# A selective-scan kernel: the sum over the states accumulated in PSUM by fp32 transposes instead of products with the identity

**Profiler page.** One profiled execution on the slowest core, in us unless ns is written; L12 is line 12 of the kernel. 1 busy time (PEld: TensorE's weight loads), 2 busy tenths in 40 slices (PEclk: granted clock), 3 DMA queues, 4 the chain that ended last, 5 costly groups with the idle time before them and its releaser, 6 DMA issues. The chain is left out here.

```text
span 477.5 us, 8965 instructions
## 1 busy us (share of the span) xinstructions
PE 380.8 (80%) x2247; PEld 269.6 (56%) x2248; DVE 294.0 (62%) x835; ACT 253.4 (53%) x597; POOL 250.6 (52%) x249
## 2 busy tenths in 40 slices
PE   2989659999990499598888888887999399999930
PEld 2746659999990233132222222266468299899930
DVE  6768114444441777989999999988581134344413
ACT  5453326655560668756676666757442065466510
POOL 3478715545543202667777777730777334455534
PEclk9989969999996599879999999997699799999985
DMA  7612724687734000000000000000114636767617
GB/s 231 202 52 74 241 56 118 186 222 200 197 117 157 22 0 0 0 1 1 0 0 0 0 0 0 0 1 2 50 58 130 199 87 189 198 180 203 190 35 234
DMA packets 38909, 45.76 MB, mean 96 GB/s; under 512 B 6194, under 2 KB 23368, under 8 KB 38880
## 3 DMA queue, kind: packets, MB, share of 16 engines
q1 hardware_dynamic: 34192, 36.94, 28.3%
q0 software_dynamic: 4544, 8.47, 5.0%
q10 hardware_dynamic: 144, 0.00, 0.0%
HBM read 34.82 MB, written 11.49 MB: 97 GB/s over the span
## 5 line engine op out<-in xcount | busy, mean ns | idle before, releaser
L604 ACT ACTIVATE place<-bank,place 128x128 f32<-128x128 f32 x312 | 89.2, 369 | 92.6 <-PE bank L1152 92.6
L456 POOL DMA_INDIRECT back<-slot_y,slot_x x78 | 76.7, 984 | 93.9 <-DVE slot_y L899 79.1
L495 POOL TENSOR_TENSOR place<-place 128x512 f32<-128x512 f32 x64 | 81.3, 1270 | 32.4 <-DVE place L1023 32.2
L445 POOL DMA_INDIRECT slots<-rows,slot x64 | 67.3, 1052 | 48.4 <-DVE rows L827 30.2
L1152 PE MATMUL bank<-place 128*128 128x128 f32 x624 | 85.7, 283 | 0.0
L1167 PE MATMUL bank<-wproj,place 128*128 x624 | 83.4, 277 | 1.8 <-issue 0.9
L1023 DVE TENSOR_TENSOR_SCAN place<-bank,place 128x512 f32<-128x512 f32 x64 | 80.6, 1260 | 0.1
L1152 PEld LDWEIGHTS bank<-place 128*128 128x128 f32 x624 | 78.9, 199 | 0.5 <-DVE place L887 0.4
L1167 PEld LDWEIGHTS bank<-wproj,place 128*128 128x128 f32 x624 | 75.8, 192 | 3.2 <-issue 3.0
L1273 PE MATMUL bank<-place,ident 128*128 128x512 f32 x128 | 67.8, 611 | 1.6 <-POOL place L495 1.6
L702 ACT ACTIVATE bank<-back_sb,a_neg 128x512 f32<-128x512 f32 x64 | 44.3, 692 | 35.9 <-DVE place L1023 35.9
(11 more groups left out here) (147 smaller groups left out, 456.6 us busy)
## 6 DMA issues: line engine op xcount, KB each, us to landing
place<-in_L_ffn_Wfc_b_dram SPq DMA_DIRECT2D x78, 258.0 KB, 3.3
slot_x<-slots SPq DMA_DIRECT2D x78, 65.0 KB, 2.9
back_sb<-back SPq DMA_DIRECT2D x8, 512.0 KB, 6.1
back<-slot_y,slot_x POOLq DMA_INDIRECT x78, 3.3
slots<-pad_rows SPq DMA_DIRECT2D x16, 65.0 KB, 2.0
xres<-_attn_hidden_states_dram SPq DMA_DIRECT2D x4, 256.0 KB, 3.9
slots<-rows,slot POOLq DMA_INDIRECT x64, 2.6
out_dram<-xres SPq DMA_DIRECT2D x4, 256.0 KB, 2.4
```

Source lines behind the costliest of these rows:

```text
L445: pool.indirect_dma_start(out=slots_dram[:, :], out_offset=bass.IndirectOffsetOnAxis(ap=slot[:, k, t:t + 1], axis=0), in_=rows[:, k, t, :] ...
L456: pool.indirect_dma_start(out=back_dram[:, :], out_offset=bass.IndirectOffsetOnAxis(ap=slot_x[:, r, ID:ID + 1].bitcast(I32), axis=0), in_= ...
L495: pool.tensor_tensor(seen[:, c, :], state[:, c, :], c_sb[:, c, :], ALU.mult).then_inc(seen_ok, 1)
L604: ins = nc.scalar.activation(slot_h[:, r % NEAR, h, :], bank[FC_BANK[r % NEAR]][:, h * P:(h + 1) * P], ACT.Gelu_apprx_tanh, bias=slot_w[:, ...
```

**Starting point.**

| what | value |
|---|---|
| time, median of 3 runs | 480.2 us (480.19 to 480.42) |
| profiled execution, own time / span | 479.26 us / 477.5 us |
| busy in the span: PE, DVE, ACT, POOL | 380.8, 294.0, 253.4, 250.6 us |
| loop of 64 steps | about 200 to 315 us of the span |
| the sum L1273, 128 passes of 128x512 fp32 | 67.8 us busy |
| starts on PE at 205 us, granted clock 0.50: B, C, sum, next B | 205.44, 205.86, 206.29, 208.00 us |
| first product with W_out | 316.34 us |
| the last copy of C on ACT (L707) | 0.58 us |

**Computes.**

```python
def _selective_scan(u, delta, A, Bm, Cm, Dp):
    dA = jnp.exp(jnp.einsum('bdl,dn->lbdn', delta, A))
    dBu = jnp.einsum('bdl,bnl,bdl->lbdn', delta, Bm, u)
    Ct = jnp.transpose(Cm, (2, 0, 1))
    h0 = jnp.zeros(dA.shape[1:], dA.dtype)

    def step(h, inp):
        dA_t, dBu_t, C_t = inp
        h = dA_t * h + dBu_t
        return (h, jnp.einsum('bdn,bn->bd', h, C_t))
    _, ys = jax.lax.scan(step, h0, (dA, dBu, Ct))
    y = jnp.transpose(ys, (1, 2, 0))
    return y + u * Dp[None, :, None]
...
y = _selective_scan(x, delta, A, Bm, Cm, D)
y = jnp.transpose(jnp.concatenate([y, z], axis=1), (0, 2, 1))
return y @ W_out
```

**Patch.** The sum of a step is made by four transposes of 128x128 of `seen`, which is now the stationary operand, with the identity as the moving one; they accumulate into the same bank, which then holds y turned over, tile by tile. After the loop ScalarE copies each bank into `seen`, ahead of its Gelus, and TensorE turns each copy back by four transposes, after the last sum. VectorE's `y` waits for those.

```diff
@@ act, mamba
                 scan_steps(act, decays)
                 for c in range(NCH):
+                    act.wait_ge(summed, STEPS - NCH + c + 1)
+                    nc.scalar.activation(seen[:, c, :], bank[4 + c][:, :], ACT.Copy).then_inc(yT_ok, 1)
+                for c in range(NCH):
                     act.wait_ge(z_conv, c + 1)
                     nc.scalar.activation(z[:, chunk(c), :], z[:, chunk(c), :], ACT.Gelu,
                                          bias=vec[:, B_Z:B_Z + 1]).then_inc(z_ok, 1)
@@ dve, mamba
                 scan_steps(dve, scan)
                 for c in range(NCH):
-                    dve.wait_ge(summed, STEPS - NCH + c + 1)
+                    dve.wait_ge(y_turned, c + 1)
 
                     nc.vector.scalar_tensor_tensor(y[:, c * CH:(c + 1) * CH], u[:, c * CH:(c + 1) * CH], vec[:, SKIP:SKIP + 1],
                                                    bank[4 + c][:, :], ALU.mult, ALU.add).then_inc(y_ok, 1)
@@ pe, add_state
-                    nc.tensor.matmul(bank[4 + c][:, :], ident[:, :], seen[:, c, :], start=known(n) and n == 0,
-                                     stop=known(n) and n == STATES - 1).then_inc(summed, 1)
+                    for t in range(TPC):
+                        ins = nc.tensor.matmul(bank[4 + c][:, t * P:(t + 1) * P], seen[:, c, t * P:(t + 1) * P], ident[:, :],
+                                               start=known(n) and n == 0 and t == 0,
+                                               stop=known(n) and n == STATES - 1 and t == TPC - 1,
+                                               is_transpose=True, skip_group_check=True)
+                    ins.then_inc(summed, 1)
@@ pe, after the loop
                 scan_steps(pe, sums)
                 add_state(STATES - 1, NCH - 2)
                 add_state(STATES - 1, NCH - 1)
+                for c in range(NCH):
+                    pe.wait_ge(yT_ok, c + 1)
+                    for t in range(TPC):
+                        ins = nc.tensor.transpose(bank[4 + c][:, t * P:(t + 1) * P], seen[:, c, t * P:(t + 1) * P], ident[:, :])
+                    ins.then_inc(y_turned, 1)
```

More of the change, by code:

```diff
@@ L277, in macaron @@
         summed = sem("summed")
+        yT_ok = sem("yT_ok")
+        y_turned = sem("y_turned")
         y_ok = sem("y_ok")
```

**Estimate beforehand.** VectorE was taken to bound the loop. At full clock 480.2 - 1.3 + 2.5 = 481.4 us, at half clock 480.2 - 1.3 + 1 + 3.7 + 2 = 485.6 us; predicted 485.0 us, between 480.6 and 489.0.

**Outcome.** The kernel now needs 0.6% more time.

The changed kernel takes 482.4 us (median; 481.2 to 483.8) against 479.8 us for the kernel before on the same chip: ratio 1.006, 95% interval 1.004 to 1.008. It is slower by 1.9 to 3.8 us. The profiled execution took 483.1 us, its span 481.1 us.

What follows compares the result with a forecast made beforehand.

Steps and rivals of the forecast that it cites:

- VectorE bounds the loop, so cheaper sums buy nothing in its even part: Loop's even part: VectorE is busy all 80 us, 1.76 us a step, so cheaper sums on TensorE gain nothing there.
- The wait at the loop's start goes, -1.3 us: Loop's start, clock 0.50: the drive's two waits for TensorE, 0.65 us and about as much again, vanish, about -1.3 us.
- ScalarE's Gelus now follow the last sum, +2.5 us: Behind the loop: copy 0.58, table 1.28 and first Gelu 0.64 delay the first product with W_out by 2.5 us.
- The clock, 0.6 for a loop at half clock: TensorE's clock: transposes don't keep it up, held likelier at 0.6, giving 485.6 us.
- about 1 us lost in the loop: In the loop, where the clock stays low: some 1 us lost in all.
- sixteen turns at half clock (3.7 us): Behind the loop, if the clock is low: sixteen transposes at 0.23 us make 3.7 us instead of 2.5.
- 2 us lost by half-speed products with W_out: Behind the turns, if the clock is low: first products with W_out run at half speed, some 2 us more.
- The prediction's way to a faster kernel, an early load of the Gelu table: Tail: early table load and full-clock turns add only about 0.8 us against 1.3 saved, 479.7 us; faster 0.07.
- 481.4 us at full clock: Whole kernel, turns hidden in ScalarE's 2.5 us at full clock: 480.2 - 1.3 + 2.5 = 481.4 us.
- 485.6 us at half clock: Whole kernel if transposes don't keep the clock up, chance 0.6: 480.2 - 1.3 + 1 + 3.7 + 2 = 485.6 us.

**Why the prediction had the direction, and which of its steps failed.**

**VectorE bounds the loop, so cheaper sums buy nothing in its even part: held.** The prediction read this from VectorE's 80 busy us of 80. The changed kernel frees TensorE (6.6 to 7.1 us busy of 10 instead of about 8.4), and VectorE stays at 10.00 of 10. Two kernels with less work on TensorE (one transpose of a sum's four, or broadcasts of 32 columns instead of 512), whose clock was 0.50 in the loop's even part, kept the same 110.3 us from first to last scan.

**The wait at the loop's start goes, -1.3 us: held, a little small.** Two drives had waited for the broadcast of B behind a sum that took 1.71 us at half clock; four transposes take about 0.9 us, and VectorE's wait fell from 1.3 to 0.0 us. From first to last scan it is 110.3 us instead of 111.9, so -1.6 us; the last 0.3 us are not traced to anything. All six kernels with transposes in the loop gave 110.3 or 110.4, both with products 111.9.

**ScalarE's Gelus now follow the last sum, +2.5 us: held in kind, but it is one of two causes, and the tail costs 3.3 us.** The main cause of the measured slowdown is this tail: from the last scan to the first product with W_out it is 6.9 us instead of 3.6. Two chains run side by side behind the last sum and are done within about half a us of each other. On ScalarE copy, table load and first Gelu (0.60, 1.28 and 0.64 us) end at about 318.3 us. On TensorE sixteen transposes (3.47 us at half clock) stand ahead of the products in its order; the last starts at about 318.7 us, and the first product at 318.80. So in the changed kernel TensorE came last, by little.

With the copies given to VectorE, so that the Gelus were early again, the tail stayed at 7.0 us and the kernel at 483.2 us. With products in the loop, which left the clock at 1.00, the sixteen transposes took 1.91 us and TensorE waited for the Gelu instead: 6.8 us. So ScalarE's chain alone costs 3.2 us where the prediction had 2.5: its three instructions do take 2.5 us, but in that run 1.16 us from the start of the last sum to the copy and 0.34 us from the end of the Gelu to the product come on top, and only 0.97 us from last sum to product falls away. Only with both eased, two turns moved into TensorE's waits and the Gelus begun ahead of the last sum, did the tail fall to 4.9 us, and the time to 480.9 us.

**The clock, 0.6 for a loop at half clock: this step failed.** The prediction held it likelier that transposes don't keep the clock up, for about 1 us lost in the loop, sixteen turns at half clock (3.7 us) and 2 us lost by half-speed products with W_out. In the loop the granted clock was 1.00, but for one dip that cost VectorE nothing. With the broadcasts narrowed to 32 columns, so that TensorE had hardly anything but transposes, it was 0.50; with the broadcasts whole and only one transpose of the four, it was 0.50 as well (one run each); with both whole, 1.00. So the transposes, with their weight loads, do count towards the clock. That they count as much as products is not shown: with products the clock stood at 1.00 through the even part, and all four kernels with whole broadcasts and four transposes dipped to about 0.83 in one or two stretches of 10 us.

The 2 us for half-speed products did not come. Sixteen transposes, with nothing else on TensorE, ran at 0.50, and the products with W_out that followed had full speed, 0.39 us a pair, with a clock of 0.89 in 318 to 321 us: the clock was up again, with no work on TensorE before that but the transposes that were thought not to count. With the narrowed broadcasts it rose amid the sixteen transposes, 1.5 us ahead of the first product. Where no transposes stood ahead of these products (transposes in the loop, nothing turned back), the first of them did run at half clock, and all took 8.1 us instead of 6.8.

The turns did run at half clock, 3.47 us for a forecast 3.7, but that was luck: the clock had been up in the loop and fell only at about 312 us. TensorE then waited 1.05 and 1.03 us for the last products of GpSimd, where with the longer sums before it had waited 0.63 and 0.65 us and the clock had stayed at 1.00. With two turns moved into these waits it stayed at 1.00 too.

The Trainium skill, "TensorE: Matmul & The Clock Gate", Part 4, says that the full clock doesn't engage for TensorE's transpose mode. These traces do not agree, for fp32 transposes beside broadcasts: 1.00 with four a sum, 0.50 with three quarters of them taken away. The measurement decides.

**The prediction's way to a faster kernel, an early load of the Gelu table: did not come.** ScalarE loads the Gelu table at 316.36 us, behind its last copy.

**The sum.** The forecast of 4.8 us above the kernel before was too high; 2.6 us (ratio 1.006, 1.004 to 1.008) were measured. Neither of its two cases, 481.4 us at full clock and 485.6 us at half clock, came as written: the loop had the full clock and the turns the half one. Of the 2.6 us the traces show 1.7 us to the last scaling of the layer norm: -1.6 in the loop, +3.3 behind it. From 479.8 us that gives 481.5 us, and it is luck that the case with the full clock comes so near, from a tail of 2.5 us.

About 1 us remains, in code that the change doesn't touch. The two profiled spans differ by 3.6 us: 1.7 as above, 0.8 ahead of the first scan and 1.1 behind the layer norm. In the second feed-forward the first products ran at a clock of 0.72 in 350 to 355 us, against 1.00 before, and came 0.7 us later after the layer norm. Whether this follows from the change stays open: the first scan, behind the same code, started between 198.8 and 202.7 us in the eight profiled executions, and the kernel with both causes eased, which had 1.00 there and was level at the layer norm, still took 1.3 us more than the kernel before.

**What to carry to other kernels.**

Where VectorE is busy for the whole of a loop, cheaper work on TensorE buys only the stretches in which VectorE waited for it; look for them where TensorE is slow, here at the loop's start at half clock, and price what the change adds behind the loop by its whole length, handovers between engines too, as little else hides it there. When several short chains are put behind a last sum, easing one of them shows nothing while another is as long: test each alone and then both. Work that a later engine needs early (here Gelus and their table load) should not be queued behind a copy that waits for the end of a loop, though here moving it alone gained nothing.

**What the runs showed of the hardware.**

- Accumulating fp32 transposes, with their weight loads, count towards TensorE's clock: broadcasts with four transposes a step held 1.00 but for a dip, broadcasts with one transpose, and four transposes with narrow broadcasts, 0.50 each (one run of each of the two). With narrow broadcasts the clock rose from 0.50 to 1.00 amid sixteen transposes with nothing else on TensorE.
- At half clock the loop lost nothing where that was seen: the changed kernel's drives began 1.77 us apart at 0.50 (204.46, 206.23, 208.00 us), and two kernels with less work on TensorE took 110.3 us from first to last scan at 0.50 in the even part, as did the changed kernel at 1.00.
- A sum of 512 columns by four fp32 transposes takes a little over half of the time of the same sum by a product with the identity: on TensorE 0.60 us of busy time against 1.02 at full clock, 1.06 against 1.92 at half.
